# Expert products on fp16 halves in both layers, three down products into one accumulation, and later stores

### What does this kernel compute?

```python
def step(acc, p):                                   # layer 0, experts of width F = 408
    uw, ub, gw, gb, dw, db, w = p
    h = jax.nn.silu((xf @ gw.T + gb) * (xf @ uw.T + ub))
    return (acc + w[:, None] * (h @ dw.T + db), None)
...
h = jax.nn.silu(jnp.einsum('td,ehd->teh', xt, W1)) * jnp.einsum('td,ehd->teh', xt, W3)   # layer 1, width 352
out = jnp.einsum('teh,edh->ted', h, W2)
y = jnp.einsum('te,ted->td', cw, out)
...
xn = _layernorm(x, axis=-1)
x = x + _L0_attn_ref(xn, L0_attn_W_qkv) + _L0_ffn_ref(xn, ...)
xn = _layernorm(x, axis=-1)
x = x + _L1_attn_ref(xn, ...) + _L1_ffn_ref(xn, ...)
```

### What was edited?

The expert products of both layers run on fp16 halves. The normalised rows are stored, scattered and loaded as two fp16 halves side by side, so the tiles arrive split and TensorE transposes both halves; the projection stages write the second half with one more subtraction per row tile. The weights of layer 0 are brought in eight rounds and split by ScalarE and VectorE inside tiles 2 to 9 of the first half of its attention, which is now unrolled. In layer 0 the bias of the down product is one more row of the weights, the product of the two up results moves from VectorE to GpSimd, and hidden and down turn one step later. The hidden tile is transposed into one of two banks, and the down result has one bank in place of two. A tile's result is stored after the load that is 5 (layer 0) or 4 (layer 1) steps further on; it was 2.

```diff
 
 
@@ -121,20 +122,21 @@
...
+            behind = 5 if l == 0 else 4
+
             def step(j, k):
                 if not (isinstance(j, int) and j >= NTILE - 4):
                     load(j + 4, k)
-                if not known_below(j, 2):
-                    store(j - 2, k % 2)
+                if not known_below(j, behind):
+                    store(j - behind, (k + behind) % 2)
...
+        def round_hi_act(act, l, r):
+            loads = r // 2 + 1 if l == 1 or r < 4 else 2 * (r // 2)
+            act.wait_ge(loaded_share[l][r % 2], 16 * loads)
+            whole, hi, _ = round_of_weights(l, r)
+            act.activation(hi, whole, ACT.Copy).then_inc(weights_hi[l], 1)
+
+        def round_lo_dve(dve, l, r):
+            dve.wait_ge(weights_hi[l], r + 1)
+            whole, hi, lo = round_of_weights(l, r)
+            dve.tensor_tensor(lo, whole, hi, ALU.subtract).then_inc(weights_split[l], 1)
...
+            def product(j, k):
+                pool.wait_ge(s["both_ready"], j + 1)
+                if not known_below(j, 2):
+                    pool.wait_ge(s["hid_ready"], j - 1)
+                pool.tensor_tensor(pre[:, k, :], both[:, k, 0, :], both[:, k, 1, :], ALU.mult).then_inc(s["pre_ready"], 1)
+            tile_loop(pool, 0, NTILE, product, unroll=8, tail=5)
...
-                        in_=XN[:, n, :], in_offset=None).then_inc(s["scattered"], 16)
+                        in_=XH[:, n, :], in_offset=None).then_inc(s["scattered"], 16)
+            if l == 0:
+                moe_pool(pool)
...
+            pe.wait_ge(weights_split[l], ROUNDS)
...
             def turn_in(j, k):
                 pe.wait_ge(s["xe_loaded"][k], 16 * (turn_of(j, 4) + 1))
                 if not known_below(j, 1):
-                    pe.wait_ge(tile_copied, j)
-                pe.transpose(PS[:, 4, 0:P], xe[:, k, :], ident[:]).then_inc(s["xe_t"], 1)
+                    pe.wait_ge(s["xeT_ready"], j)
+                for i in range(2):
+                    mm = pe.transpose(PS[:, 4, 64 * i:64 * i + 64].bitcast(F16), xe16[:, k, i, :], identh[:])
+                mm.then_inc(s["xe_t"], 1)
 
             def up(j, k):
                 e = expert(j, 1)
-                pe.wait_ge(tile_copied, j + 1)
+                pe.wait_ge(s["xeT_ready"], j + 1)
                 if not known_below(j, 2):
-                    pe.wait_ge(s["pre_ready"], j - 1)
+                    pe.wait_ge(s["both_ready"] if l == 0 else s["hid_ready"], j - 1)
                     if l == 1:
-                        pe.wait_ge(s["hid_ready"], j - 1)
-
-                for x, w in [(None, None)] if l == 0 else PARTS:
-                    rows = xeT[:, k, :] if l == 0 else xeT_parts[:, k, x, :]
-                    from_ = w_in if l == 0 else w_in_parts[w]
+                        pe.wait_ge(s["pre_ready"], j - 1)
+                for x, w in PARTS:
                     for c in range(2):
-                        mm = pe.matmul(PS[:, 2 * k + c, 0:FW], rows, from_[:, bass.ds(e, 1), c * FW:(c + 1) * FW],
-                                       start=(l == 0 or (x, w) == PARTS[0]), stop=(l == 0 or (x, w) == PARTS[-1]))
+                        mm = pe.matmul(PS[:, 2 * k + c, 0:FW], xeT_parts[:, k, x, :],
+                                       w_in_parts[l][w][:, bass.ds(e, 1), c * FW:(c + 1) * FW],
+                                       start=((x, w) == PARTS[0]), stop=((x, w) == PARTS[-1]))
...
             def turn_hidden(j, k):
                 pe.wait_ge(s["hid_ready"], j + 1)
-                if not known_below(j, 1):
-                    pe.wait_ge(hidden_copied, j)
+                if not known_below(j, 2):
+                    pe.wait_ge(s["hid_rest"], j - 1)
...
+                    mm = pe.transpose(PS[0:m, 5 + 2 * k, c * P:(c + 1) * P], hid[:, k, f:f + m], ident[:])
...
             def down(j, k):
-                e = expert(j, -1)
+                e = expert(j, -2 if l == 0 else -1)
+                pe.wait_ge(s["hid_rest"], j + 1)
+                if not known_below(j, 1):
+                    pe.wait_ge(s["ye_ready"], j)
+                bank = PS[:, 6, 0:D]
+                for c, m in enumerate(chunks):
+                    with_bias = m + 1 if l == 0 and c == 0 else m
+                    for i in range(2):
+                        pe.matmul(bank, hidT[0:with_bias, k, 0, c, :],
+                                  w_dn_parts[l][0:with_bias, bass.ds(e, 1), c, (1 - i) * D:(2 - i) * D],
+                                  start=(c == i == 0), stop=False)
+                    mm = pe.matmul(bank, hidT[0:m, k, 1, c, :], w_dn_parts[l][0:m, bass.ds(e, 1), c, 0:D],
+                                   start=False, stop=(c == len(chunks) - 1))
                 mm.then_inc(s["dn_done"], 1)
...
+            late_by = 1 if l == 0 else 0
...
             def step(j, load):
                 k = load % 2
                 last = isinstance(j, int) and j >= NTILE - 2
+                if not last:
+                    turn_in(j + 2, (load + 2) % 4)
                 if not (last and j == NTILE - 1):
                     up(j + 1, 1 - k)
-                if not last:
-                    turn_in(j + 2, (load + 2) % 4)
-                turn_hidden(j, k)
-                if not known_below(j, 1):
-                    down(j - 1, 1 - k)
+                if not known_below(j, late_by):
+                    turn_hidden(j - late_by, (k + late_by) % 2)
+                if not known_below(j, late_by + 1):
+                    down(j - late_by - 1, (k + late_by + 1) % 2)
...
-                act.activation(XN[:, bass.ds(n, 1), :], xn_fixed[:, k, :].unsqueeze(1), ACT.Copy).then_inc(s["xn_ready"], 1)
+                act.activation(XH[:, bass.ds(n, 1), 0:D], xn_fixed[:, k, :].unsqueeze(1), ACT.Copy).then_inc(s["xn_ready"], 1)
...
+                if first == 0 and 2 <= n < 2 + ROUNDS:
+                    round_hi_act(act, 0, n - 2)
...
             exps(first, 0)
-            tile_loop(act, first, end, step)
+            if first == 0:
+                for n in range(end):
+                    step(n, n % 2)
+            else:
...
-                act.activation(xeT[:, k, :] if l == 0 else xeT_parts[:, k, 0, :], PS[:, 4, 0:P],
-                               ACT.Copy).then_inc(s["xeT_ready"], 1)
+                act.activation(xeT16[:, k, :], PS[:, 4, 0:P].bitcast(F16), ACT.Copy).then_inc(s["xeT_ready"], 1)
...
             def copy_hidT(j, k):
+                if known(j, 0) and l == 0:
+                    act.wait_ge(ones_row, 1)
...
+                rows, cols = (CH0[0], 4 * P) if l == 0 else (P, 3 * P)
+                act.activation(hidT[0:rows, k, 0, :, :].rearrange("p a b -> p (a b)"), PS[0:rows, 5 + 2 * k, 0:cols],
+                               ACT.Copy).then_inc(s["hidT_ready"], 1)
+
+            def step0(j, k):
                 last = isinstance(j, int) and j >= NTILE - 2
                 if not last:
                     copy_xeT(j + 2, k)
-                if l == 0:
-                    copy_hidT(j, k)
-                if not (last and j == NTILE - 1):
+                silu(j, k)
+                if not known_below(j, 1):
+                    copy_hidT(j - 1, 1 - k)
...
+            def step1(j, k):
+                if not (isinstance(j, int) and j == NTILE - 1):
                     silu(j + 1, 1 - k)
-                if l == 1:
-                    copy_hidT(j, k)
-            copy_xeT(0, 0)
...
+            def rest_of_row(n, k):
+                dve.wait_ge(s["xn_ready"], n + 1)
+                dve.tensor_tensor(XH[:, bass.ds(n, 1), D:2 * D], xn_fixed[:, k, :].unsqueeze(1), XH[:, bass.ds(n, 1), 0:D],
+                                  ALU.subtract).then_inc(s["xn_rest"], 1)
...
+                if not (isinstance(n, int) and n == NT - 1):
+                    rest_of_row(n + 1, 1 - k)
...
+                if first == 0 and 2 <= n < 2 + ROUNDS:
+                    round_lo_dve(dve, 0, n - 2)
...
-                        dve.wait_ge(s["hid_t"], j - 1)
...
+            def biased(j, k):
                 e = expert(j, 1)
                 dve.wait_ge(s["up_done"], j + 1)
-                if not known_below(j, 1):
-                    dve.wait_ge(s["pre_ready"], j)
-                dve.tensor_tensor(both[:], PS[:, 2 * k:2 * k + 2, 0:FW],
+                if not known_below(j, 2):
+                    dve.wait_ge(s["pre_ready"], j - 1)
+                dve.tensor_tensor(both[:, k, :, :], PS[:, 2 * k:2 * k + 2, 0:FW],
                                   b_in[:, bass.ds(e, 1), :].rearrange("p o (c f) -> p (o c) f", c=2),
                                   ALU.add).then_inc(s["both_ready"], 1)
-                dve.wait_ge(s["both_ready"], j + 1)
+
+            def product(j, k):
+                dve.wait_ge(s["pre_ready"], j + 1)
                 if not known_below(j, 2):
-                    dve.wait_ge(s["hid_ready"], j - 1)
-                dve.tensor_tensor(pre[:, k, :], both[:, 0, :], both[:, 1, :], ALU.mult).then_inc(s["pre_ready"], 1)
-
```

(217 more changed lines are left out.)

84 lines of the change are left out of this document (24 added, 60 removed).

### What does the profiler show before the change?

One profiled execution on the slowest core, in us unless ns is written; L12 is line 12 of the kernel. 1 busy time (PEld: TensorE's weight loads), 2 busy tenths in 40 slices (PEclk: granted clock), 3 DMA queues, 4 the chain that ended last, 5 costly groups with the idle time before them and its releaser, 6 DMA issues. The chain is left out here.

```text
span 1464.5 us, 29197 instructions
## 1 busy us (share of the span) xinstructions
PE 1271.5 (87%) x8628; PEld 744.5 (51%) x8629; DVE 1021.3 (70%) x3000; ACT 770.3 (53%) x1879; POOL 261.3 (18%) x267
## 2 busy tenths in 40 slices
PE   5598699999894748988888999999999999999997
PEld 4377377777663512356665444444444444444445
DVE  5734366666565898956665788888888888888843
ACT  4354244444452614644444566666566666556664
POOL 0077100000477047600000101110011111011130
PEclk9899799999997956999999999999999999999999
DMA  9611111111112002311111000000000000000001
GB/s 322 273 49 51 42 47 43 45 45 41 37 52 65 1 27 80 107 41 56 53 53 44 14 2 9 9 9 4 7 9 9 9 9 7 3 8 9 9 23 58
DMA packets 65048, 65.06 MB, mean 44 GB/s; under 512 B 11222, under 2 KB 56982, under 8 KB 64598
## 3 DMA queue, kind: packets, MB, share of 16 engines
q1 hardware_dynamic: 54428, 37.68, 8.5%
q0 software_dynamic: 10528, 26.23, 5.5%
HBM read 34.38 MB, written 29.23 MB: 43 GB/s over the span
## 5 line engine op out<-in xcount | busy, mean ns | idle before, releaser
L1257 ACT ACTIVATE arena<-PS 128x384 f32<-128x384 f32 (+3 forms) x768 | 345.8, 492 | 215.2 <-PE PS L1137 195.4
L1133 PE MATMUL PS<-arena 128*128 128x384 f16 (+3 forms) x768 | 254.4, 332 | 7.8 <-ACT arena L1257 6.5
L1113 PE MATMUL PS<-arena 128*128 128x512 f16 (+3 forms) x768 | 231.8, 337 | 32.5 <-DVE arena L1323 16.5
L1134 PE MATMUL PS<-arena 66*128 66x384 f16 (+3 forms) x768 | 253.7, 331 | 0.0
L475 PE MATMUL PS<-weights,xeT 128*128 x710 | 189.5, 398 | 30.5 <-issue 13.6
L324 POOL DMA_INDIRECT gat<-slots_out,slot x64 | 60.4, 944 | 746.4 <-DVE X L930 539.2
L1343 DVE TENSOR_REDUCE maxima<-PS 128x1 f32<-128x512 f32 x256 | 160.1, 682 | 9.7 <-PE PS L1113 9.7
L1154 PE MATMUL PS<-arena 128*32 128x512 f32 (+3 forms) x1536 | 163.7, 498 | 0.4 <-ACT arena L1257 0.4
L313 POOL DMA_INDIRECT slots_in<-XN,slot x128 | 127.9, 999 | 122.8 <-DVE slot L798 77.2
L1133 PEld LDWEIGHTS PS<-arena 128*128 128x128 f16 x768 | 74.7, 97 | 144.6 <-ACT arena L1257 84.0
L1113 PEld LDWEIGHTS PS<-arena 128*128 128x128 f16 x768 | 74.4, 98 | 140.2 <-DVE maxima L1343 36.6
(11 more groups left out here) (174 smaller groups left out, 1881.3 us busy)
## 6 DMA issues: line engine op xcount, KB each, us to landing
slots_in<-gat POOLq DMA_DIRECT2D x2, 4608.0 KB, 30.1
xe<-slots_in SPq DMA_DIRECT2D x142, 64.0 KB, 1.8
slots_out<-ye SPq DMA_DIRECT2D x142, 64.0 KB, 1.6
arena<-in_w SPq DMA_DIRECT2D x8, 544.0 KB, 3.7
weights<-in_w_in SPq DMA_DIRECT2D x1, 3264.0 KB
arena<-in_b_in SPq DMA_DIRECT2D x1, 3264.0 KB
X<-in_x SPq DMA_DIRECT2D x4, 512.0 KB, 6.2
slots_in<-XN,slot POOLq DMA_INDIRECT x128, 2.2
```

What stands on the lines that cost most here:

```text
L1113: fill(u, lambda: pe.matmul(PS[:, bank, 0:width], lt_hl[:, k, h, i * P:(i + 1) * P], lat_hi[:, bass.ds(b * SEQ + c * 512, width)], start=T ...
L1133: pe.matmul(where, lat_hi[:, keys], lt_hl[:, k, h, queries], start=True, stop=False)
L1134: mm = pe.matmul(where, lat_lo[0:RANK + 2, keys], lt_hm[0:RANK + 2, k, h, queries], start=False, stop=(lo > 0))
L1257: act.activation(prob1[j % 2][:, h, lo:lo + width], PS[:, e % 3, 0:width], ACT.Exp, scale=RANK ** -0.5).then_inc(exp1_done, 1)
```

### How fast was the old version?

| what | value |
| --- | --- |
| median of 3 runs | 1465.63 us (1464.91 to 1467.93) |
| the profiled execution's own time | 1466.31 us |
| span of its profile | 1464.5 us |
| TensorE busy | 1271.5 us (87%) |
| VectorE busy | 1021.3 us (70%) |
| ScalarE busy | 770.3 us (53%) |
| GpSimd busy | 261.3 us (18%) |

### What was predicted before the run?

TensorE was taken to set the pace in both expert stages. From 1465.6 us, savings of 20 us (10 per layer) and costs of 10 us gave about 1455.6; predicted 1455.5 us, range 1442 to 1471.

### What happened to the run time?

The kernel now needs 5.2% more time.

The changed kernel takes 1542.86 us (1539.73 to 1544.17, 4 runs) against 1465.43 us (4 runs): a ratio of 1.0522, with a 95% interval of 1.0502 to 1.0542. It is slower by 77 us; the forecast was 1455.5 us and a range up to 1471. The profiled execution took 1539.73 us, its span is 1537.9 us.

The account below looks back on a forecast made before the run.

Parts of the forecast that it names:

- The up products save 0.33 us per tile, down gives 0.14 back, 10 us in layer 0.: Layer 0 expert stage: fp16 up saves 0.33 us, down loses 0.14; less exposed waits, 0.15 us per tile, 10 us.
- Half of the idle time in layer 1 goes, 10 us.: Layer 1 before up: shorter chain and two hidden-tile banks halve 0.32 us idle, saving 0.15 us per tile, 10 us.
- The costs are 10 us.: Projection stages' row subtractions 5 us, splitting rounds in the first attention half 2 us, longer layer 0 pipeline drain 3 us.
- The way to slower that I named: Layer 0: sequencer gaps eat its gain; layer 1 keeps gaps, projections pay fully; about 1473 us; slower overall had chance 0.25.

### Why was the prediction wrong?

**The main cause.** The kernel is 77 us slower because the longer peel of the expert loop (four tiles for two) moved the start of an eight-word register load in its table from column 0 or 4 to column 2 or 6. The load then takes 1.94 us on TensorE, not 0.59, 32 times, and 1.84 us on VectorE, not 0.60, 16 times. With the table begun two columns later in SBUF and made eight columns longer, and nothing else changed, the loads took 0.59 us and the changed kernel 1465.63 us, 1.0001 of the kernel before (0.9991 to 1.0011). The same shift made in the kernel before, where it breaks the alignment, made that 1527.34 us. With the table begun one column later, and as much longer, the changed kernel took 1542.58 us in one execution, as slow as without the edit. Why a load is slow from such a start no run shows.

**How 1.34 us becomes so much.** The first to last up product of the changed kernel spans 238.0 us in layer 0 and 208.4 us in layer 1; with the aligned table 194.5 and 177.9 us. The changed kernel is thus 43.5 and 30.5 us longer there. (The two profiled executions, 1539.73 and 1472.02 us, lie 67.7 us apart: the second was the longest of its eleven, and behind the last up product it has 665.2 us, the changed kernel 659.1.) In layer 0 TensorE's idle time at a load rose from 16.0/14 = 1.14 us to 30.0/13 = 2.31 us, 18.6 us over the 16 loads; in layer 1 from 16.1/14 = 1.15 us to 26.5/11 = 2.41 us, 20.1 us over 16. For the remaining 25 and 10 us the traces offer the clock behind the gaps and, in layer 0, VectorE's own slow loads, which cost 10 us where they alone were slow (1475.65 us against 1465.63). After the gap of 2.08 us the granted clock fell to 0.50, the 1.2 GHz level, and four transposes took 1.06 us in place of 0.60. The mean clock from first to last up product was 0.87 in layer 0 and 0.93 in layer 1. As an estimate from these, some 62 and 29 us ran at the 1.2 GHz level, which can cost up to half of that, 31 and 15 us. How the remainder parts between the two in layer 0 was not isolated by a run.

In the changed kernel all 16 gaps of layer 0 (1.96 to 2.55 us) were followed by such a fall, but only 8 of the 16 of layer 1 (2.13 to 2.68 us). Behind a gap of 2.66 us the six up products ran at full clock, behind one of 2.26 us they didn't:

```profile
733.08 0.27 PE L500 MATMUL PS<-identh,xe 128*128 128x128 f16 x2 [2.66 <-issue]
733.46 1.07 PE L512 MATMUL PS<-weights,xeT 128*128 x6
...
744.44 0.27 PE L500 MATMUL PS<-identh,xe 128*128 128x128 f16 x2 [2.26 <-issue]
744.71 1.61 PE L512 MATMUL PS<-weights,xeT 128*128 x6
```

So the length of the gap alone doesn't say whether the clock falls. With the table aligned, no gap (0.89 to 1.39 us) was followed by a fall. The Trainium skill, TensorE: Matmul & The Clock Gate, Part 1, says that activity is what releases the throttle and that idle leads back to 1.2 GHz; the traces agree in direction.

**"The up products save 0.33 us per tile, down gives 0.14 back, 10 us in layer 0."** Right in direction and a little small, but partly by luck. With the load aligned, layer 0's span from first to last up product was 194.5 us against 208.4 us in the kernel before: 13.9 us gained. In the changed kernel it was 238.0 us, so this gain was there and was outweighed three times over. Two errors offset each other in it. The products saved far more: over 150 us TensorE's busy time fell from 147.14/51 = 2.89 us per tile to 133.95/55.2 = 2.43 (331 records of the up product, six to a tile). Down gave nothing back, for its twelve products took 0.84 us at full clock (305.01 to 305.85 us of the aligned kernel) where the four in fp32 had taken 1.06. The forecast had 0.90 us for nine such products because it added two rows whose work overlaps, 29.8 + 21.6 us; the line as a whole was busy for 42.39 us, 0.74 per tile. Against that, TensorE's idle time rose from 0.06 us per tile to 0.29, nearly all of it "issue" at the loads (16.0 us in 14 places), of which little showed between the fp32 products.

```profile
650.00:790.00 140.00, 42.39 (x513) 35.24 (x513) 1.00 0.19 54
...
200.00:350.00 150.00, 133.95 (x1321) 104.94 (x1320) 102.74 (x164) 79.28 (x165) 57.45 (x56) 1.00 0.17 48
```

The first row is the line of the down product alone in layer 1 of the kernel before, TensorE's matmuls and then its weight loads; the second is layer 0 of the aligned kernel.

**"Half of the idle time in layer 1 goes, 10 us."** Wrong, and not because of the alignment. With the aligned table layer 1 spans 177.9 us, against 176.4 before. The idle time that I put down to dependences, and hoped that shorter chains and a second bank would take away, goes with the register load. In the kernel before it is 14 waits in 57 tiles, one to a load: from 700 to 760 us six loads start, 703.0 to 752.3 us, and behind each TensorE stands idle for 0.98 to 1.50 us. Three of these six gaps are put down to a VectorE product and not to "issue", which is what misled. With the aligned table 1.15 us of "issue" remain at each load (0.59 us of them the load itself), and no semaphore ends them.

**"The costs are 10 us."** Too small, by a few us. With the aligned table the first up product starts 7.5 us later than in the kernel before (167.3 against 159.8), because the last scatter of layer 0 starts at 162.1 and not at 154.7 us. Why the scatters end later was not isolated. The eight splitting rounds do lengthen the attention there: TensorE's waits for one of ScalarE's copies rose from 1.1 us (once) to 11.0 us (8 times). But TensorE spent 15.2 us waiting for the first scattered tile in the kernel before and still 6.0 us in the aligned one, so the longer attention by itself doesn't set the start. From the last up product of layer 0 to the first of layer 1 there are 264.6 us, before 257.9. So the aligned kernel has a gain of 13.9 us, a loss of 1.5 in layer 1 and some 14 us of costs ahead of and between the stages, and ends about where it began. This part too of the forecast, 10 us faster, was wrong: without the slow loads the whole change was worth nothing (1.0001).

**The step that failed.** The way to slower that I named, sequencer gaps before the fp16 products, 1473 us, was the right place with the wrong size. I took the gaps as they stood, 10.3 us of issue in 57 tiles, and never asked what the sequencer did in them. So the sum has no term for the register load: the changed loop bounds were put at nothing, and the runs showed 77 us in their place. The view of the line `self.eng.load(...)` would have shown a load of 0.59 us behind each gap, and the diff's `peel=4` moves its address. That a moved address makes it 1.94 us could not be read from the trace before, in which all 48 loads of eight take 0.59 to 0.63 us; it took a run. The Trainium skill, Runtime: NRT & Kernel Launch, Instruction fetch mechanics, gives about 200 ns per register for a register load, even in bulk, of loads from HBM and without a word on the start. By it, as an estimate, eight registers take 1.6 us. The traces have, for loads from SBUF, 1.94 us at one start and 0.59 at another, so the measurement decides against one figure for both.

The later store, one of the things the change is named for, has no part in the loss: it is in the aligned kernel as well, which keeps the time of the kernel before. What it is worth by itself was not tried.

### What carries over to other kernels?

When a loop's peel, start or unroll changes, recompute the start of every slice whose column depends on them, register loads above all; here a start at a multiple of four 4-byte columns was worth 77 us of 1543, and padding the table by two columns restores it. When a profile says "issue" before an instruction, list the sequencer's own instructions there: they are not counted as busy, yet 32 loads held TensorE up, and behind 24 of the 32 gaps of about 2 us and more came work at half the clock. Before the kernel is judged by such a change, run it with the alignment put right, since the arithmetic part of the change may be even or better. And when the busy times of several groups are added, look whether their work overlaps: here two rows of 51.4 us together were 42.39 us of TensorE's time.

### What did the runs show of the hardware?

- A load of eight registers from SBUF took 0.59 us where its slice started at column 0 or 4 of the table and 1.94 us on TensorE (1.84 to 1.89 on VectorE) where it started at column 2, 3, 6 or 7. It was the same in two kernels, with and without GpSimd at work; the median load of a single register took 0.31 us in both the kernel before and the changed one.
- TensorE's idle gaps of about 1.1 us every four tiles left the clock at 1.00 in the stretches shown; with gaps of 2.3 to 2.4 us it averaged 0.87 in layer 0 and 0.93 in layer 1. In layer 1 a gap of 2.66 us was followed by full clock and one of 2.26 us by the 1.2 GHz level.
- GpSimd's product of 128x408 fp32 values took 1.05 us, VectorE's 0.58 us.
